# Making a one-hot on ScalarE instead of VectorE in the edge loop of a graph network

## What was changed

VectorE's comparison leaves its step. ScalarE makes the same matrix, at the start of its own step: for each of the four items it writes |lane - column| into a new buffer `apart` with an Abs activation (the bias is the edge's lane number, the scale is -1), and then one activation over all four, Relu(1 - apart), writes `oh`. Lane numbers are whole, so the result is 1 where they are equal and 0 elsewhere. The Relu waits for the four Abs, and for the sums of step n-4.

```diff
+        apart = sb("apart0", [P, G, P], F32)
+        distances, = sems(nc, "m0", "distances")
 ...
+            def onehots(n, s):
+                if there(n - 1):
+                    act.wait_ge(onehot, n)
+                for i in range(G):
+                    act.activation(apart[:, i, :], net.lane[:, :], ACT.Abs, bias=net.local0[:, cols(n * G + i, 1)],
+                                   scale=-1.0).then_inc(distances, 1)
+                if there(n - RING):
+                    act.wait_ge(added, n - (RING - 1))
+                act.wait_ge(distances, n * G + G)
+                act.activation(oh[:, s, :, :], apart[:, :, :], ACT.Relu, bias=net.ones[:, 0:1], scale=-1.0)\
+                    .then_inc(onehot, 1)
+
             def step(n, s, turn):
+                onehots(n, s)
                 act.wait_ge(gathered[s], (turn + 1) * (16 * G))
                 act.copy(idx[:, s, :], net.src0[:, cols(n * G + TURN, G)]).then_inc(idx_ready, 1)
 ...
-                if there(n - RING):
-                    dve.wait_ge(added, n - (RING - 1))
-                dve.tensor_tensor(oh[:, s, :, :], spread(net.lane[:, :].unsqueeze(1), [P, G, P]),
-                                  spread(net.local0[:, cols(n * G, G)].unsqueeze(2), [P, G, P]), ALU.is_equal)\
-                    .then_inc(onehot, 1)
```

## The program it belongs to

```python
score = jnp.einsum('ehd,ehd->eh', K[src], Q[dst]) / np.sqrt(DH)   # 8 heads of 16
score = jnp.exp(jnp.clip(score, -5.0, 5.0))
m = V[src] * score[:, :, None]
wV = jax.ops.segment_sum(m, dst, num_segments=n)
z = jax.ops.segment_sum(score, dst, num_segments=n)
```

## Where the time went without the edit

| what | value |
|---|---|
| time before, median of 3 runs (lowest to highest) | 2,682.61 us (2,677.88 to 2,685.36) |
| the profiled execution, its own time | 2,679.41 us |
| its span | 2,677.8 us |
| busy share: TensorE matmul, VectorE, GpSimd, ScalarE | 77%, 70%, 66%, 19% |
| granted TensorE clock, mean over the span | 0.641 |

### Its profile

The page is one execution under the profiler, slowest core; times in us unless marked ns, Lnnn a source line. Parts: engine busy times, 40 slices in busy tenths (PEclk is TensorE's granted clock), DMA queues, the critical chain, the costliest instruction groups (busy, mean ns, idle before and its releaser), DMA issues. The chain is left out here.

```text
span 2677.8 us, 50554 instructions
## 1 busy us (share of the span) xinstructions
PE 2071.2 (77%) x11734; PEld 1691.9 (63%) x11735; DVE 1862.4 (70%) x4150; ACT 507.2 (19%) x1655; POOL 1756.7 (66%) x1796
## 2 busy tenths in 40 slices
PE   2499988999999999976575777777777777777752
PEld 1288888889888999875344555555555555555532
DVE  3577776555555655655776888888788887888744
ACT  2200000000000000005651222222222222222123
POOL 1577777777777777740017777777777777777713
PEclk9655555555555555557786777777777777678665
DMA  3544444444444444451499666666666666656621
GB/s 86 158 118 119 118 122 119 124 125 127 127 125 127 128 129 126 127 103 14 154 328 289 181 157 159 161 155 160 158 158 160 159 157 158 160 155 159 156 42 52
DMA packets 276405, 377.66 MB, mean 141 GB/s; under 512 B 70962, under 2 KB 213903, under 8 KB 276353
## 3 DMA queue, kind: packets, MB, share of 16 engines
q0 software_dynamic: 84816, 235.59, 33.4%
q1 hardware_dynamic: 187952, 139.66, 19.0%
q10 hardware_dynamic: 3588, 1.84, 0.3%
HBM read 320.87 MB, written 56.04 MB: 141 GB/s over the span
## 5 line engine op out<-in xcount | busy, mean ns | idle before, releaser
L1684 POOL DMA_INDIRECT kv_<-kv,idx_ x912 | 881.2, 966 | 478.2 <-issue 266.7
L1165 POOL DMA_INDIRECT kv<-kv,idx x808 | 821.8, 1017 | 270.2 <-issue 222.5
L1273 PE MATMUL psum<-msg,oh 128*128 128x128 f32 x1616 | 620.3, 487 | 48.2 <-issue 31.2
L2019 PE MATMUL psum<-q,oht_ 128*128 x2736 | 351.1, 254 | 224.1 <-DVE prod_ L1864 199.1
L1273 PEld LDWEIGHTS psum<-msg,oh 128*128 128x128 f32 x1616 | 432.3, 327 | 72.2 <-issue 72.0
L2019 PEld LDWEIGHTS psum<-q,oht_ 128*128 128x128 bf16 x2736 | 257.6, 104 | 344.0 <-issue 288.3
L1275 PEld LDWEIGHTS psum<-msg,oh 128*128 128x128 f32 x1616 | 437.6, 330 | 0.0
L1220 DVE TENSOR_TENSOR prod<-kv,psum 128x512 f32<-128x512 f32 x202 | 138.8, 687 | 336.4 <-DMA kv<-kv,idx 335.2
L2050 PE MATMUL psum<-msg_,oh_ 128*48 128x144 f32 x1824 | 361.1, 366 | 12.9 <-issue 8.6
L1275 PE MATMUL psum<-msg,oh 128*128 128x8 f32 x1616 | 348.7, 290 | 0.0
L1263 PE MATMUL psum<-q,oht 128*128 x2424 | 313.0, 297 | 42.7 <-DVE prod L1220 41.2
(11 more groups left out here) (305 smaller groups left out, 2085.5 us busy)
## 6 DMA issues: line engine op xcount, KB each, us to landing
rows_<-key_rows SPq DMA_DIRECT2D x228, 128.0 KB, 3.9
rows<-local_rows SPq DMA_DIRECT2D x202, 128.0 KB, 3.2
table<-out_ SPq DMA_DIRECT2D x228, 78.8 KB
kv<-qkv SPq DMA_DIRECT2D x25, 660.0 KB
kv_<-kv,idx_ POOLq DMA_INDIRECT x912
kv<-kv,idx POOLq DMA_INDIRECT x808
q_parts<-q_parts SPq DMA_DIRECT2D x25, 480.0 KB
q<-q_parts SPq DMA_DIRECT2D x25, 480.0 KB, 8.0
```

The costliest lines, as they stand in the source:

```text
L1165: pool.indirect_dma_start(kv[:, s, i, :], None, net.kv0, bass.IndirectOffsetOnAxis(ap=idx[:, s, i:i + 1], axis=0))\
L1273: pe.matmul(net.psum[:, cols(blocks[i] * D, D)], oh[:, s, i, :], msg[:, s, i, 0:D], start=False, stop=False, skip_group_check=True)
L1684: pool.indirect_dma_start(kv[:, s, i, :], None, net.kv1, bass.IndirectOffsetOnAxis(ap=idx[:, s, i:i + 1], axis=0))\
L2019: last = pe.matmul(ps[:, i * D:(i + 1) * D], oht[:, o, i * P:(i + 1) * P], q1[:, cols(groups[i] * (3 * D) + part * D, D)], start=(part == ...
```

## On the chip

Faster: a run takes 1.1% less time than it did.

The changed kernel takes 2,652.86 us (median of 4 runs, 2,650.80 to 2,658.26) against 2,683.99 us for the kernel before beside it: a ratio of 0.9888, 95% interval 0.9875 to 0.9902, so 31 us or 1.1% less. The profiled execution has a span of 2,652.2 us.

A forecast was written before the change was run, and what follows sets the result against it. The prediction took GpSimd's gather queue in layer one's edge loop as the bound. VectorE's saved time counted nothing and ScalarE's work fitted, so only 12 us from shorter gathers counted: 2,671 us, range 2,640 to 2,692.

The forecast's parts named there:

- GpSimd's gather queue sets the pace: Layer one's edge loop, 202 steps: four gathers of 1.01 + 0.30 us make 5.3 us a step; TensorE close second.
- VectorE's wait for gathered rows: Layer one's edge loop: VectorE idles in every step, waiting for gathered rows; no size given.
- VectorE's 139 us of saved busy time are worth nothing directly: Edge loop: 202 comparisons of 0.687 us leave VectorE, none on the gather queue, so no direct gain.
- ScalarE's new work fits: Edge loop: four activations of about 478 ns and one of 586, 2.5 us a step, against 4.95 us idle.
- The way to a slower end that the prediction named: ScalarE's exp and index copy queue behind the one-hot; a tenth of 2.5 us showing per step gives 2,733 us; slower 0.12.
- Shorter gathers return 15 ns each, 12 us in all: Edge loop's 808 gathers: removing the 687 ns comparison shortens each by 15 ns, 12 us together.
- the 93 ns between two stretches with more and less VectorE work: Mean gather 1,064 ns where VectorE also derives layer two's lists, 971 ns later; a busier VectorE goes with longer gathers.
- the prediction's 971: Mean gather in ns, 152.50 / 157, in the later stretch, after VectorE derives layer two's lists.
- two SBUF inputs, which the prediction named beside the sum: VectorE instructions with two SBUF inputs, like the comparison, contend with GpSimd, per the skill; rows agree in direction only; no size.

## Review

### Why the prediction was right about the direction and wrong about the size

**The main cause.** The comparison read two tensors from SBUF. A GpSimd gather that started while it ran waited for its end: of 84 gathers that started well inside a comparison (at least 0.04 us after its start and 0.135 us before its end), 83 took over 0.97 us and the last one 0.97, against 0.946 us for the median gather, and a long gather ended 0.82 us after the instruction that held it. Such gathers cost 26.4 us in the kernel before and none in the changed one, where all 808 gathers together got 32.0 us shorter. With VectorE making the comparison again, for nobody, the changed kernel took 2,690.9 us against 2,683.5 for the kernel before; with a reduction of the same length and one SBUF input in its place it took 2,660.8 us. So it is the kind of instruction, not VectorE's load, that made gathers long.

**"GpSimd's gather queue sets the pace": right.** Gathers and the issue ahead of them fill the 900 us between 200 and 1,100 us in both kernels, and the loop became shorter by what the gathers did: 32.0 us less in gathers, 0.6 us more idle time between them, 31.4 us between the first start and the last end. VectorE's wait for gathered rows, which the prediction saw in every step, stood in 191 of the 202 steps of the kernel before.

**"VectorE's 139 us of saved busy time are worth nothing directly": right.** VectorE's busy time fell from 1,862 to 1,735 us. With the reduction in place of the comparison it is back at 1,852 us, and the ratio to the kernel before is still 0.9911.

**"ScalarE's new work fits": right, with its terms off.** One Abs took 389 ns from start to end, not 478, and the busy time of four is 224.2 / 176 = 1.27 us, as they overlap; the Relu took 722 ns, not 586. Together that is 2.0 us a step, and ScalarE still idles 488.7 of 900 us ahead of the index copy. The way to a slower end that the prediction named, exp and index copy queueing behind the one-hot, cost nothing: with no one-hot made after the fourth step the time was 2,659.8 us, no better than the 2,652.9 of the changed kernel, and less the time that gathers were held up the loop took 1,013.7 us without and 1,012.5 with ScalarE's new work.

**"Shorter gathers return 15 ns each, 12 us in all": the step that failed.** The term was the right one and had the right sign; its size was wrong: 1,017 to 978 ns is 39 ns each, 32 us over 808 gathers. The forecast took a small part of the 93 ns between two stretches with more and less VectorE work, as if the effect were a mild slowing of every gather by VectorE's load. The comparison had no part in that difference. In the stretch from 330 to 430 us (mean gather 1,064 ns) the pieces that derive layer two's lists held gathers up by 92 ns on the mean, and from 800 to 1,000 us, after the last of these pieces at 441 us, by nothing (mean 977 ns; the prediction's 971 is a little low, as it also counts the gathers that the window cuts). The comparison's own share was alike in both, 19 and 18 ns, and 33 ns over the whole loop. So the sign came out right because the comparison has two SBUF inputs, which the prediction named beside the sum and did not use in it.

The effect is all or nothing: most gathers take 0.95 us, and one that meets the wrong instruction is delayed by the rest of that instruction but for its last 0.13 us, 0.31 us on the mean for the comparison (26.4 us over 85 gathers). The comparison was the largest single source of it, 26.4 of 58.2 us. The price could be read before the change from a timeline of gathers and VectorE side by side: count the gathers that end 0.82 us after a comparison. The other 5 to 6 us by which gathers got shorter came from other collisions that fell differently (pieces that derive lists 7.4 us less, message products some 2 us more). They move with the moments at which gathers start: over the kernels before and after and the three variants of the latter, the pieces held gathers up for 12.3 to 19.7 us and message products for 6.5 to 15.3 us, with the same such instructions in each. So the three kernels without the comparison (the changed one, the one with the reduction, the one that makes no one-hot) gained 23 to 31 us. In all five the loop's time less the excess of its gathers is 1,012 to 1,015 us.

The Trainium skill ("SBUF — State Buffer", section "SBUF: two separate sides") states that VectorE and GpSimd share a port pair as an exclusive lock, held for a whole instruction by whichever of them starts first, where VectorE runs a two-port mode, or reads two SBUF inputs while GpSimd's instruction reads SBUF. This trace agrees on VectorE's side: the delay ends with the instruction, and the product with a PSUM input and the score reduction never caused one (0 of 57 and 0 of 124 gathers that started well inside them, in the kernel before). On GpSimd's side it does not: of 88 comparisons that began 0.02 to 0.8 us after the start of a gather, none took more than 0.70 us, where the mean comparison takes 0.69, so none waited for that gather's end. One SBUF input alone doesn't make an instruction harmless: the 355 ns one that makes the transposed one-hot held 27 gathers in the kernel before, and one-input pieces that handle 1,024 columns in 0.69 us held 8. That these run in a two-port mode is not shown here.

### What to carry to other kernels

Where GpSimd's gather queue has no gap, look at the spread of single gathers, not their mean: a median of 946 ns under a mean of 1,017 says that some wait. Lay them beside VectorE's timeline, and find out which instructions hold gathers. What held none here were a product with one input in PSUM and reductions; moving a two-input comparison to ScalarE gave 31 us of 2,684. Price such a move by counting collisions, and expect the count to shift by some microseconds as the others fall differently; a mean over stretches hides them.

### What the runs showed of the hardware that was not expected

- A gather was held by what ran on VectorE as it started: 191 of the 192 long gathers of the kernel before match such an instruction. One that started at 641.62 us, 0.17 us into a comparison, took 1.34 us; one whose comparison began 0.03 us after its own start took 0.95 us.
- A held gather ended 0.81 to 0.83 us after the instruction that held it, be it the comparison, the message product or the transposed one-hot, and 0.76 us after a scan instruction; an undisturbed one takes 0.945 us in all.
- The 355 ns instruction from fp16 to bf16, with one SBUF tensor input, also holds gathers: of 37 that started well inside it, 27 were long, by 0.08 us on the mean.
